# Attention over image quarters in fp32: where ScalarE's and VectorE's side work stands inside a slot

## The chip, the cores and the metric

One NeuronCore of a Trainium2 chip runs the whole program. The metric is the device time of one execution in microseconds (us), lower is better. Engines are named as in the profile: PE (TensorE; PEld is its weight load), ACT (ScalarE), DVE (VectorE), POOL (GpSimd), SP (SyncE, which issues all DMAs here).

## What is computed

The input x is 8 x 256 x 64 x 64 fp32. Each image is cut into 2 x 2 areas of 1024 tokens with 256 channels; each area has its own weights. Cut to what matters:

```python
qkv = einsum('balc,adc->bald', xa, W_in) + b_in          # a = area, l = token, c = 256
scores = einsum('balhd,bamhd->bahlm', q * scale, k)      # 8 heads of 32 channels, 1024 x 1024
attn = softmax(scores, axis=-1)
o = einsum('bahlm,bamhd->balhd', attn, v)
y = einsum('balc,adc->bald', o, W_out) + b_out + xa      # residual
y = (y - mu) * rsqrt(var + 1e-5) * gamma + beta          # over the 256 channels
```

## The kernel before

There are 32 (area, image) pairs. `turns` emits 34 turns (-1 to 32); in turn p the kernel runs the attention of pair p (CUR), the projections q, k, v of pair p+1 (NEXT), and the output projection and layer norm of pair p-1 (LAST).

**Slots.** A turn has 32 slots: 4 steps (4 heads and half of the queries each) of 8 key tiles. In a slot PE makes 4 score tiles (`scores`, L672, 128 x 512 into the two banks of ps_s) and 4 half tiles for the row maxima of three slots later (`max_half`, L687, ps_m). ACT takes the exponential of each score tile (`exps`, L521). DVE reduces two row maxima (`maximum`, L641). POOL adds the probabilities into `sums` (L444): four adds of 512 columns for a step's first key tile, two adds of 1024 columns for each of the next five. In odd slots PE ends with the probabilities-by-values products of two earlier slots (`weighted`, L700). Everything else is a "fill" (list FILL): after slot u (END) PE makes a projection (L765 q and k, L776 v, L746 output), a row sum (`rowsum`, L724 and L730, ends of slots 1, 9, 17, 25), a mean or a variance (L754), always into the one bank ps_x, so a fill waits until the fill before it was read (semaphore x_freed).

**Places.** Each engine's order is written out. ACT calls `others(turn, u, 0)`, then exponential 0, `others(.., 1)`, exponential 1, and so on to `others(.., 4)` behind exponential 3. DVE calls `others(.., 0)`, maximum 0, `others(.., 1)`, maximum 1, `others(.., 2)`. The tables of the diff give, as (slot, place), which half (t or m of the two halves of 128 channels) stands where:

- X_HIGH, X_LOW: x of the next pair is split into `x_hi` (ACT, L495) and `x_lo` = x - x_hi (DVE, L617). Both read `x_raw`, which is the tile `scratch`. The first projection that needs them stands in slot 6.
- CENTRE (DVE, L622, y - mean) and SQUARES (ACT, L499, into `scratch`, waits for the centred half); the variance matmul stands in slot 11.
- SPREAD (DVE, L604): the reciprocal root, which POOL makes (L415, L417) between step 1's and step 2's adds, is spread over columns; SP then sends it out by DMA into `scratch`.
- RESCALE (DVE, L625, y * root) and AFFINE (ACT, L502, gamma and beta, waits for the rescaled half); then y is stored.

**Who waits for whom.** PE's score tile 2 of a slot needs the slot's exponential 0 to be done (two banks of ps_s). PE's maxima tiles of a slot need the two maxima of the slot before. POOL's first adds need the exponentials of the slot's tiles one by one; later adds need two at a time. A slot's exponentials stand on ACT behind whatever the tables put ahead of them.

Of the kernel before, what the change touches and what calls it, by code (L numbers as in the profile page):

```python
# [81 lines left out]

EARLY = [slot - 1 for slot, where, _, _, _ in FILL if where == MID]

X_HIGH, X_LOW = {(1, 0): (0, 1)}, {(1, 0): (0, 1)}
CENTRE, SQUARES = {(8, 2): (0,), (9, 0): (1,)}, {(9, 0): (0,), (9, 4): (1,)}
SPREAD = (19, 2)
RESCALE, AFFINE = {(24, 2): (0,), (25, 0): (1,)}, {(25, 0): (0,), (25, 4): (1,)}

SPLIT_AT = {5: 1, 7: 2, 9: 3}  # L90

# [62 lines left out]
def build(nc, x, w_in, b_qk, b_v, w_out, b_out, gamma, beta, ident_in, out):  # L154
    with ExitStack() as ctx:
# [107 lines left out]
        def x_bank(turn, n):  # L263

            if turn.edge(-1):
                return (ps_x[:, :], ps_s[:, 0, :], ps_s[:, 1, :], ps_o[:, :])[n % 4]
            if turn.edge(PAIRS):
                return (ps_x[:, :], ps_m[:, 0, 0:HALF], ps_m[:, 0, HALF:TOKENS], ps_m[:, 1, 0:HALF])[n % 4]
            return ps_x[:, :]
# [179 lines left out]
        def _(act):  # L449
# [28 lines left out]
            def others(turn, u, place):  # L478
                p, last = turn.pair, turn.pair.plus(-1)
                for slot, where, kind, i, whose in turn.fill:  # L480
                    if kind == "maxrow" and (u, place) == (slot, 2 if where == MID else 0):
                        n = turn.filled(kind, i)
                        act.wait_ge(x_filled, n + 1)
                        if not turn.edge(-1):
                            act.wait_ge(crows_loaded, turn.whose(whose).at(N_CROWS, 32 * i))
                        act.activation(max_hi[:, :], x_bank(turn, n)[0:CHUNKS, 0:P], ACT.Copy).then_inc(max_hi_made, 1)
                    if kind == "mean" and (u, place) == (slot + 1, 0):
                        act.wait_ge(x_filled, turn.filled(kind, i) + 1)
                        act.activation(stat_q[:, :], x_bank(turn, turn.filled(kind, i))[:, 0:QUARTER], ACT.Copy).then_inc(x_freed, 1)
                if u > 0 and place == (0 if u - 1 in EARLY and not turn.edge(-1) else 2):  # L490
                    projected(turn, u - 1)
                if NEXT in turn.has:
                    for t in X_HIGH.get((u, place), ()):
                        act.wait_ge(x_loaded, p.plus(1).at(N_X, N_X))
                        act.activation(x_hi[:, t, :], x_raw[:, t, :], ACT.Copy).then_inc(x_hi_made, 1)  # L495
                if LAST in turn.has:
                    for m in SQUARES.get((u, place), ()):
                        act.wait_ge(centred, last.at(CT, CT if m else 1))
                        act.activation(stat_all if m else square, y[:, m, :], ACT.Square).then_inc(sq_done, 1)  # L499
                    for m in AFFINE.get((u, place), ()):  # L500
                        act.wait_ge(y_scaled, last.at(CT, m + 1))
                        act.activation(y[:, m, :], y[:, m, :], ACT.Identity, bias=gb[:, 1, m:m + 1],  # L502
                                       scale=gb[:, 0, m:m + 1]).then_inc(y_final, 1)
                if turn.edge(-1) and place == 4 and u in SPLIT_AT:
                    a = SPLIT_AT[u]
                    act.wait_ge(raw_loaded[a], 16)
                    act.activation(split[a][0].bitcast(F32R), raw[a], ACT.Copy).then_inc(split_hi, 1)
# [33 lines left out]
        def _(dve):  # L541
# [54 lines left out]
            def variance(turn, u, place):  # L596
                pair = turn.pair.plus(-1)
                for slot, _, kind, i, whose in turn.fill:
                    if kind == "var" and (u, place) == (slot + 1, 0):
                        dve.wait_ge(x_filled, turn.filled(kind, i) + 1)  # L600
                        dve.transpose(stat_v[:, :], x_bank(turn, turn.filled(kind, i))[:, 0:QUARTER]).then_inc(x_freed, 1)
                if (u, place) == SPREAD:
                    dve.wait_ge(rstd_done, pair.at(1, 1))
                    dve.transpose(stat_q[:, :], spread(rstd_col[:, :])).then_inc(rstd_spread, 1)  # L604

            def others(turn, u, place):
                last, nxt = turn.pair.plus(-1), turn.pair.plus(1)
                projected(turn, u, place)
                for slot, where, kind, i, whose in turn.fill:
                    if kind == "maxrow" and (u, place) == (slot, 1 if where == MID else 0):  # L610
                        dve.wait_ge(max_hi_made, turn.whose(whose).at(STEPS, i + 1))
                        dve.tensor_tensor(max_lo[:, :], x_bank(turn, turn.filled(kind, i))[0:CHUNKS, 0:P],
                                          max_hi[:, :].bitcast(F32), ALU.subtract).then_inc(x_freed, 1)
                if NEXT in turn.has:
                    for t in X_LOW.get((u, place), ()):
                        dve.wait_ge(x_hi_made, nxt.at(CT, t + 1))
                        dve.tensor_tensor(x_lo[:, t, :], x_raw[:, t, :], x_hi[:, t, :].bitcast(F32), ALU.subtract  # L617
                                          ).then_inc(x_lo_made, 1)
                if LAST in turn.has:
                    for m in CENTRE.get((u, place), ()):  # L620
                        dve.wait_ge(stat_loaded, last.at(N_STAT, N_STAT // 2))
                        dve.tensor_tensor(y[:, m, :], y[:, m, :], stat_all, ALU.subtract).then_inc(centred, 1)  # L622
                    for m in RESCALE.get((u, place), ()):
                        dve.wait_ge(stat_loaded, last.at(N_STAT, N_STAT))
                        dve.tensor_tensor(y[:, m, :], y[:, m, :], stat_all, ALU.mult).then_inc(y_scaled, 1)  # L625
                row_sums(turn, u, place)
                if LAST in turn.has:
                    variance(turn, u, place)
                if turn.edge(-1) and place == 2 and u in SPLIT_AT:
                    a = SPLIT_AT[u]  # L630
                    dve.wait_ge(split_hi, a)
                    dve.tensor_tensor(split[a][1].bitcast(F32R), raw[a], split[a][0], ALU.subtract
                                      ).then_inc(split_lo, 1)
# [10 lines left out]
            def emit(turn):  # L644
                for u in range(SLOTS):
                    others(turn, u, 0)
                    maximum(turn, u, 0)
                    others(turn, u, 1)
                    maximum(turn, u, 1)
                    others(turn, u, 2)  # L650
# [203 lines left out]
```

## Time and profile before

| | |
|---|---|
| time, median of 3 runs | 4356.31 us (4356.12 to 4357.57) |
| the profiled execution | 4360.04 us, its span 4358.2 us |
| mean granted PE clock | 0.987 of full |
| busy: PE, POOL, DVE, ACT | 96%, 86%, 74%, 62% of the span |
| chain that ended last | PE 84%, DVE 8%, ACT 4%, issue 3% |

The busy shares of PE and POOL are means over the whole span; the rows of a single slot, further down, tell who waits for whom there. The 32 turns with attention repeat nearly the same picture.

### The profile page before, as it was taken

To read this page: it belongs to the slowest core of one execution; us is meant where nothing else is said; L and a number is where in the kernel's file an instruction comes from. 1 tells how busy PE (TensorE), PEld (TensorE's weight loads), DVE (VectorE), ACT (ScalarE), POOL (GpSimd) and SP (SyncE) were. 2 spreads that over 40 slices of the span, in tenths; PEclk is the share of its full clock that TensorE was granted. 3 is DMA by queue.
4 is the path that set the end of the run, shared out by engine and by line. 5 is a ranking of instruction groups with operands and counts; after the bars stand their busy time and mean duration, and the time that the engine had idled before them with its cause. 6 is when DMAs were issued, how large, how long until landed. Compare 5 with 4: busy or idle time off the path is not lost.

```text
span 4358.2 us, 62442 instructions
## 1 busy us (share of the span) xinstructions
PE 4170.6 (96%) x23200; PEld 2383.2 (55%) x23200; DVE 3226.4 (74%) x3333; ACT 2706.6 (62%) x4868; POOL 3733.1 (86%) x1865
## 2 busy tenths in 40 slices
PE   8999999999999999999999999999999999999996
PEld 5555555555555555555555555555555555555552
DVE  6777777777777777777777777777777777777774
ACT  3666666666666666666666666666666666666664
POOL 3988888888889888888888898888888888988886
PEclk8999999999999999999999999999999999999998
DMA  5323234323243232343332432323432324323221
GB/s 163 78 70 80 68 82 98 86 66 89 70 98 93 71 81 64 83 98 91 75 74 71 97 93 70 80 67 82 112 86 68 75 68 97 93 72 82 65 71 44
DMA packets 173198, 356.57 MB, mean 82 GB/s; under 512 B 32992, under 2 KB 72032, under 8 KB 172896
## 3 DMA queue, kind: packets, MB, share of 16 engines
q1 hardware_dynamic: 172896, 352.58, 33.2%
q8 instruction: 186, 3.05, 0.3%
q14 instruction: 116, 0.95, 0.1%
HBM read 77.21 MB, written 38.27 MB: 26 GB/s over the span
## 4 chain that ended last, share of the span: by engine, by line
PE 84%; DVE 8%; ACT 4%; issue 3%; DMA 0%; SPq 0%; ACTq 0%; POOLq 0%; POOL 0%; DVEq 0%
PE ps_s L672 23%; PE ps_o L700 22%; PE ps_m L687 18%; PE ps_x L765 6%; DVE row_neg L641 5%; PE ps_x L746 4%; PE ps_x L776 3%; PE ps_x L724 3%; PE ps_x L730 3%; ACT probs L521 2%; ACT x_hi L495 1%; PE ps_x L754 1%; DVE y L625 1%; DVE y L622 1%; DVE parts L558 1%
## 5 line engine op out<-in xcount | busy, mean ns | idle before, releaser
L521 ACT ACTIVATE probs<-ps_s 128x512 f32<-128x512 f32 x4096 | 2285.4, 598 | 1401.8 <-PE ps_s L672 1395.3
L444 POOL TENSOR_TENSOR sums<-sums,probs 128x1024 f32<-128x1024 f32 x1280 | 3006.9, 2386 | 135.7 <-ACT probs L521 135.7
L641 DVE TENSOR_REDUCE row_neg<-ps_m 128x1 f32<-128x1024 f32 x2048 | 2442.5, 1215 | 690.8 <-PE ps_m L687 678.3
L672 PE MATMUL ps_s<-q_stack,k_stack 98*128 98x512 f32 x4096 | 1603.7, 446 | 137.5 <-ACT probs L521 129.4
L672 PEld LDWEIGHTS ps_s<-q_stack,k_stack 98*128 98x128 f32 x4096 | 732.4, 188 | 882.1 <-ACT probs L521 446.7
L687 PE MATMUL ps_m<-k_stack,q_stack 96*128 96x512 f32 x4096 | 1138.1, 398 | 5.8 <-DVE row_neg L641 2.8
L444 POOL TENSOR_TENSOR sums<-probs 128x512 f32<-128x512 f32 x512 | 661.0, 1323 | 451.3 <-ACT probs L521 449.9
L700 PE MATMUL ps_o<-probs,v 128*32 128x512 f32 x8192 | 999.9, 606 | 0.0
L687 PEld LDWEIGHTS ps_m<-k_stack,q_stack 96*128 96x128 f32 x4096 | 768.8, 190 | 199.9 <-DVE row_neg L641 40.1
L700 PEld LDWEIGHTS ps_o<-probs,v 128*32 128x32 f32 x8192 | 215.7, 110 | 453.7 <-issue 407.9
L584 DVE STREAM_TRANSPOSE stat_t<-ps_x 128x512 f32<-128x512 f32 x127 | 91.0, 717 | 224.1 <-PE ps_x L730 224.1
L746 PE MATMUL ps_x<-attn,wo 128*128 128x512 f32 x500 | 253.5, 598 | 0.8 <-DVE attn L593 0.8
L558 DVE SCALAR_TENSOR_TENSOR parts<-ps_x,bqk,parts 128x512 fp32r<-128x512 f32 x250 | 185.5, 742 | 54.9 <-ACT parts L466 54.9
L765 PE MATMUL ps_x<-x_hi,w_hi 128*128 128x512 f32 x500 | 199.9, 400 | 12.0 <-DVE x_lo L617 12.0
L765 PE MATMUL ps_x<-x_lo,w_hi 128*128 128x512 f32 x500 | 198.6, 397 | 0.0
L765 PE MATMUL ps_x<-x_hi,w_lo 128*128 128x512 f32 x500 | 196.9, 394 | 0.0
L466 ACT ACTIVATE parts<-ps_x,bqk 128x512 fp32r<-128x512 f32 x250 | 172.6, 691 | 10.1 <-PE ps_x L765 6.9
L567 DVE SCALAR_TENSOR_TENSOR y<-ps_x,bias,y 128x512 f32<-128x512 f32 x125 | 93.2, 746 | 76.4 <-PE ps_x L746 76.4
L776 PE MATMUL ps_x<-w_hi,x_lo 128*128 128x256 f32 x500 | 141.0, 282 | 0.0
L776 PE MATMUL ps_x<-w_lo,x_hi 128*128 128x256 f32 x500 | 141.0, 282 | 0.0
L776 PE MATMUL ps_x<-w_hi,x_hi 128*128 128x256 f32 x500 | 140.9, 282 | 0.0
L746 PEld LDWEIGHTS ps_x<-attn,wo 128*128 128x128 f32 x500 | 92.4, 190 | 76.4 <-issue 65.2
(102 smaller groups left out, 2058.2 us busy)
## 6 DMA issues: line engine op xcount, KB each, us to landing
q_stack<-parts SPq DMA_DIRECT2D x256, 256.0 KB, 4.1
k_stack<-parts SPq DMA_DIRECT2D x256, 256.0 KB, 4.5
scratch<-in_x SPq DMA_DIRECT2D x32, 1024.0 KB, 5.1
q_stack<-parts SPq DMA_DIRECT2D x256, 128.0 KB, 4.4
k_stack<-parts SPq DMA_DIRECT2D x256, 128.0 KB, 4.0
y<-in_x SPq DMA_DIRECT2D x32, 1024.0 KB, 5.2
scratch<-stat_q SPq DMA_DIRECT2D x256, 128.0 KB, 2.7
out_y<-y SPq DMA_DIRECT2D x32, 1024.0 KB, 4.0
```

Source lines behind the costliest of these rows:

```text
L444: pool.tensor_tensor(acc, first, probs[:, u % PRING, cols], ALU.add).then_inc(summed, 1)
L466: act.activation(parts[:, qk, 0, half * HALF:(half + 1) * HALF], x_bank(turn, n), ACT.Identity, bias=bqk[:, 2 * g + qk:2 * g + qk + 1]).th ...
L521: act.activation(probs[:, u % PRING, j * HALF:(j + 1) * HALF], ps_s[:, j % 2, :], ACT.Exp, scale=SCALE).then_inc(exp_done, 1)
L558: dve.scalar_tensor_tensor(out=lo, in0=x_bank(turn, n), scalar=bqk[:, 2 * g + qk:2 * g + qk + 1], in1=hi.bitcast(F32), op0=ALU.add, op1=AL ...
L641: dve.tensor_reduce(row_neg[:, step % 2, c:c + 1], ps_m[:, c % 2, :], mybir.AxisListType.X, ALU.max, negate=True).then_inc(chunk_maxed, 1)
L672: pe.matmul(ps_s[:, j % 2, :], k_stack[0:ROWS, s // 2, j, t * P:(t + 1) * P], q_stack[0:ROWS, s // 2, s % 2, j, :], start=True, stop=True) ...
L687: ins = pe.matmul(ps_m[:, c % 2, mh * HALF:(mh + 1) * HALF], q_stack[0:QROWS, g, step % 2, j, lt * P:(lt + 1) * P], k_stack[0:QROWS, g, j, ...
L700: ins = pe.matmul(ps_o[DH * j:DH * (j + 1), :], v[:, parity, t, h * DH:(h + 1) * DH], probs[:, u % PRING, j * HALF:(j + 1) * HALF], start= ...
L724: ins = pe.matmul(bank[DH * j:DH * (j + 1), :], ones[:, :], probs[:, t % PRING, j * HALF:(j + 1) * HALF], start=(t == ADDS[i] + 1), stop=F ...
L746: ins = pe.matmul(bank, wo[:, t, m * P:(m + 1) * P], attn[:, t, half * HALF:(half + 1) * HALF], start=(t == 0), stop=(t == CT - 1))
L765: ins = pe.matmul(bank, wt[:, t, col:col + P], xt[:, t, half * HALF:(half + 1) * HALF], start=(t == 0 and k == 0), stop=(t == CT - 1 and k ...
L776: ins = pe.matmul(bank[:, place * CHANNELS:(place + 1) * CHANNELS], xt[:, t, kt * P:(kt + 1) * P], wt[:, t, 2 * CHANNELS:3 * CHANNELS], st ...
```

## The change

Only numbers of places move, and a table of its own keeps the first turn's split of x where it was.

```diff
-X_HIGH, X_LOW = {(1, 0): (0, 1)}, {(1, 0): (0, 1)}
-CENTRE, SQUARES = {(8, 2): (0,), (9, 0): (1,)}, {(9, 0): (0,), (9, 4): (1,)}
-SPREAD = (19, 2)
-RESCALE, AFFINE = {(24, 2): (0,), (25, 0): (1,)}, {(25, 0): (0,), (25, 4): (1,)}
+X_HIGH, X_LOW = {(1, 4): (0, 1)}, {(1, 2): (0,), (3, 2): (1,)}
+
+X_FIRST = {(0, 0): (0, 1)}
+CENTRE, SQUARES = {(8, 2): (0,), (9, 2): (1,)}, {(9, 4): (0, 1)}
+SPREAD = (17, 2)
+RESCALE, AFFINE = {(24, 2): (0,), (25, 2): (1,)}, {(25, 4): (0, 1)}
...
-                    for t in X_HIGH.get((u, place), ()):
+                    for t in (X_FIRST if turn.edge(-1) else X_HIGH).get((u, place), ()):
...
-                    for t in X_LOW.get((u, place), ()):
+                    for t in (X_FIRST if turn.edge(-1) else X_LOW).get((u, place), ()):
```

On ACT, around slots 1 and 9 of a turn (probs is an exponential, x_hi the high part, scratch<-y a square, the first parts and stat_q and v are fills of slots 0 to 8). Before:

```order
L495 ACTIVATE x_hi<-scratch 128x1024 x2
L521 ACTIVATE probs<-ps_s 128x512 x18
L486 ACTIVATE max_hi<-ps_x 16x128
...
L475 ACTIVATE v<-ps_x 128x256
L521 ACTIVATE probs<-ps_s 128x512 x6
L499 ACTIVATE scratch<-y 128x1024
L521 ACTIVATE probs<-ps_s 128x512 x2
L466 ACTIVATE parts<-ps_x,bqk 128x512
L521 ACTIVATE probs<-ps_s 128x512 x2
L499 ACTIVATE scratch<-y 128x1024
```

Now, with lines two further down:

```order
L497 ACTIVATE x_hi<-scratch 128x1024 x2
L523 ACTIVATE probs<-ps_s 128x512 x14
L488 ACTIVATE max_hi<-ps_x 16x128
...
L477 ACTIVATE v<-ps_x 128x256
L523 ACTIVATE probs<-ps_s 128x512 x8
L468 ACTIVATE parts<-ps_x,bqk 128x512
L523 ACTIVATE probs<-ps_s 128x512 x2
L501 ACTIVATE scratch<-y 128x1024 x2
```

The two high parts moved behind the four exponentials of slot 1, and both squares now stand together behind the last exponential of slot 9, ahead of those of slot 10. Slot 25 changes in the same way, with y<-y,gb in place of the squares.

On DVE, slots 1 to 3 of a turn (y<-ps_x is the residual add that frees ps_x, stat_t reads the row sums and frees ps_x, row_neg is a maximum). Before:

```order
L567 SCALAR_TENSOR_TENSOR y<-ps_x,bias,y 128x512
L617 TENSOR_TENSOR x_lo<-scratch,x_hi 128x1024 x2
L641 TENSOR_REDUCE row_neg<-ps_m 128x1 x2
L584 STREAM_TRANSPOSE stat_t<-ps_x 128x512
...
L567 SCALAR_TENSOR_TENSOR y<-ps_x,bias,y 128x512
L641 TENSOR_REDUCE row_neg<-ps_m 128x1 x2
L567 SCALAR_TENSOR_TENSOR y<-ps_x,bias,y 128x512
```

Now:

```order
L569 SCALAR_TENSOR_TENSOR y<-ps_x,bias,y 128x512
L643 TENSOR_REDUCE row_neg<-ps_m 128x1 x2
L619 TENSOR_TENSOR x_lo<-scratch,x_hi 128x1024
L586 STREAM_TRANSPOSE stat_t<-ps_x 128x512
...
L569 SCALAR_TENSOR_TENSOR y<-ps_x,bias,y 128x512
L643 TENSOR_REDUCE row_neg<-ps_m 128x1 x2
L619 TENSOR_TENSOR x_lo<-scratch,x_hi 128x1024
L569 SCALAR_TENSOR_TENSOR y<-ps_x,bias,y 128x512
```

The two low parts stood together ahead of slot 1's maxima; now one stands behind those maxima and ahead of stat_t, the other behind slot 3's maxima and ahead of the next residual add.

On DVE, slots 8 to 10 (y<-y,scratch is the centring). Before:

```order
L622 TENSOR_TENSOR y<-y,scratch 128x1024 x2
L641 TENSOR_REDUCE row_neg<-ps_m 128x1
L558 SCALAR_TENSOR_TENSOR parts<-ps_x,bqk,parts 128x512
L641 TENSOR_REDUCE row_neg<-ps_m 128x1
L584 STREAM_TRANSPOSE stat_t<-ps_x 128x512
```

Now:

```order
L624 TENSOR_TENSOR y<-y,scratch 128x1024
L643 TENSOR_REDUCE row_neg<-ps_m 128x1
L560 SCALAR_TENSOR_TENSOR parts<-ps_x,bqk,parts 128x512
L643 TENSOR_REDUCE row_neg<-ps_m 128x1
L624 TENSOR_TENSOR y<-y,scratch 128x1024
L586 STREAM_TRANSPOSE stat_t<-ps_x 128x512
```

The second half's centring moved from ahead of slot 9's maxima to behind them; the rescaling in slot 25 moves alike. PE's, POOL's and SP's orders are unchanged.

## Rows read from the trace of the kernel before

**Rows 1.** Timeline, PE, slots 1 to 4 of turn 8: start, length, operation, [idle before].

```profile
1127.65 1.03 PE L672 MATMUL ps_s<-q_stack,k_stack 98*128 98x512 f32 x2
1130.42 0.99 PE L672 MATMUL ps_s<-q_stack,k_stack 98*128 98x512 f32 x2 [0.81 <-ACT probs L521]
1131.35 1.92 PE L700 MATMUL ps_o<-probs,v 128*32 128x512 f32 x16
...
1134.91 0.73 PE L672 MATMUL ps_s<-q_stack,k_stack 98*128 98x512 f32 x2
...
1136.63 1.02 PE L746 MATMUL ps_x<-attn,wo 128*128 128x512 f32 x2
...
1138.17 1.03 PE L672 MATMUL ps_s<-q_stack,k_stack 98*128 98x512 f32 x2
1139.05 1.09 PE L687 MATMUL ps_m<-k_stack,q_stack 96*128 96x512 f32 x4
...
1140.58 1.92 PE L700 MATMUL ps_o<-probs,v 128*32 128x512 f32 x16
...
1143.86 1.03 PE L672 MATMUL ps_s<-q_stack,k_stack 98*128 98x512 f32 x2
...
1145.88 1.02 PE L746 MATMUL ps_x<-attn,wo 128*128 128x512 f32 x2
```

**Rows 2.** Timeline, ACT, slots 1 and 3 of turn 8.

```profile
1127.89 2.00 ACT L495 ACTIVATE x_hi<-scratch 128x1024 fp32r<-128x1024 f32 x2
...
1139.01 1.08 ACT L521 ACTIVATE probs<-ps_s 128x512 f32<-128x512 f32 x2 [0.50 <-PE ps_s L672]
1140.40 1.08 ACT L521 ACTIVATE probs<-ps_s 128x512 f32<-128x512 f32 x2 [0.30 <-PE ps_s L672]
```

**Rows 3.** Timeline, POOL, slots 1 and 2 of turn 8.

```profile
1130.51 5.68 POOL L444 TENSOR_TENSOR sums<-probs 128x512 f32<-128x512 f32 x4 [3.02 <-ACT probs L521]
1136.61 11.69 POOL L444 TENSOR_TENSOR sums<-sums,probs 128x1024 f32<-128x1024 f32 x5 [0.42 <-ACT probs L521]
```

**Rows 4.** Timeline, DVE, slots 1 to 3 of turn 8.

```profile
1128.26 0.75 DVE L567 SCALAR_TENSOR_TENSOR y<-ps_x,bias,y 128x512 f32<-128x512 f32 x1 [0.28 <-PE ps_x L746]
1128.97 2.36 DVE L617 TENSOR_TENSOR x_lo<-scratch,x_hi 128x1024 fp32r<-128x1024 f32 x2
...
1135.05 0.72 DVE L584 STREAM_TRANSPOSE stat_t<-ps_x 128x512 f32<-128x512 f32 x1 [1.46 <-PE ps_x L730]
...
1137.91 1.19 DVE L641 TENSOR_REDUCE row_neg<-ps_m 128x1 f32<-128x1024 f32 x1
...
1140.27 2.35 DVE L641 TENSOR_REDUCE row_neg<-ps_m 128x1 f32<-128x1024 f32 x2
```

**Rows 5.** Timeline, PE, slots 9 to 11 of turn 8.

```profile
1162.84 0.65 PE L672 MATMUL ps_s<-q_stack,k_stack 98*128 98x512 f32 x2
...
1165.83 0.98 PE L672 MATMUL ps_s<-q_stack,k_stack 98*128 98x512 f32 x2 [1.40 <-ACT probs L521]
1166.74 1.92 PE L700 MATMUL ps_o<-probs,v 128*32 128x512 f32 x16
...
1171.81 0.40 PE L672 MATMUL ps_s<-q_stack,k_stack 98*128 98x512 f32 x1
...
1173.68 0.65 PE L672 MATMUL ps_s<-q_stack,k_stack 98*128 98x512 f32 x2
...
1175.68 1.06 PE L700 MATMUL ps_o<-probs,v 128*32 128x512 f32 x8
```

**Rows 6.** Timeline, DVE, slot 9 of turn 8.

```profile
1162.98 2.35 DVE L622 TENSOR_TENSOR y<-y,scratch 128x1024 f32<-128x1024 f32 x2
```

**Rows 7.** Timeline, POOL, slot 9 of turn 8.

```profile
1165.92 5.01 POOL L444 TENSOR_TENSOR sums<-probs 128x512 f32<-128x512 f32 x4 [5.89 <-ACT probs L521]
```

**Rows 8.** Timeline, PE, slot 25 of turn 8.

```profile
1230.59 0.99 PE L672 MATMUL ps_s<-q_stack,k_stack 98*128 98x512 f32 x2 [1.59 <-ACT probs L521]
```

**Rows 9.** Timeline, DVE, slot 24 of turn 31, the last with attention.

```profile
4273.44 15.23 DVE L625 TENSOR_TENSOR y<-y,scratch 128x1024 f32<-128x1024 f32 x2 [0.20 <-DMA scratch<-stat_q]
```

**Rows 10.** Timeline, POOL, ahead of slot 25 of turn 31.

```profile
4270.18 16.28 POOL L444 TENSOR_TENSOR sums<-sums,probs 128x1024 f32<-128x1024 f32 x7
```

**Rows 11.** Sums by stretch, slot 25 of turn 7: length, busy time by engine, granted clock.

```profile
1096.36:1100.65 4.29, 4.29 (x22) 1.31 (x26) 2.34 (x3) 3.11 (x5) 4.20 (x4) 0.60 0.78 269
```

## The prediction, made before the changed kernel ran

> **What bounds the kernel now.** The table of the page gives the chain that ended last as 84% PE, so the first view is PE's timeline of one whole turn, read for idle time. Turn 8 is taken, because PE's clock is whole in it. PE has only three larger idle stretches there, each ahead of the third score tile of an odd slot and each put down to ACT's exponential: 0.81 us in slot 1 [rows 1], 1.40 in slot 9 [rows 5], 1.59 in slot 25 [rows 8]. All times with a plus below are us after the slot's first score row. What ACT does there is the second view: in slot 1 two high parts, 2.00 us, stand ahead of the exponentials [rows 2]; in slots 9 and 25 a square or an affine step waits for DVE. The third view is DVE and POOL side by side. POOL's adds and DVE's operations with two SBUF inputs (x_lo, centring, rescaling) meet nowhere in turn 8 but once: POOL's first four adds of a step take 5.01 us in slot 9 [rows 7] and 5.68 in slot 1 [rows 3], where the first was due at 1130.51 while DVE's two x_lo ran until 1128.97 + 2.36 = 1131.33 [rows 4]. The step before ended earlier, and POOL was waiting (3.02 and 5.89 us idle ahead of those adds [rows 3, 7]): today's places put these DVE operations into POOL's pauses.
>
> There is one place where DVE comes second. In turn 31 a rescaling starts at 4273.44; the two take 15.23 us together [rows 9], where two x_lo of the same size take 2.36 [rows 4]. POOL runs seven adds without a pause until 4270.18 + 16.28 = 4286.46 [rows 10]. The DVE row ends at 4288.67, so its second operation (half of 2.36, some 1.2) began near 4287.5: the first ended about 1.1 after POOL's last add. Six borders between POOL adds passed without DVE getting in. I read: a DVE operation with two SBUF inputs that arrives during POOL's adds waits until POOL pauses, then takes 1.1 us.
>
> The Trainium skill, page "SBUF — State Buffer", section "Who interferes with whom", says that such a DVE instruction contends with a GpSimd instruction that reads SBUF, and that issue order decides who blocks. By that alone the wait could end with the add in progress; the rows of turn 31 go further than the page, and the sum goes by the rows.
>
> **Slot 1: high parts behind the exponentials.** Before, `weighted` starts at +3.70; slot 3, whose front is alike (an output projection ahead of it), has it at +2.41 [rows 1]. So moving ACT's 2.00 us frees 1.29. From `weighted` to the next slot are 3.56 (1134.91 - 1131.35), so slot 2 starts at +5.97 instead of +7.26. By slot 3's rows ACT has its exponentials at +0.84 to +1.92 and +2.23 to +3.31 [rows 2]; the high parts follow, to +4.3 and +5.3, ahead of slot 2's first exponential. They cost nothing.
>
> **Slot 1: x_lo behind the maxima.** The first x_lo may start when its high part is there, +4.35. POOL starts its four adds behind the first exponential, near +1.5, and they run 5.01 us [rows 7], to +6.5, with no pause, as each exponential is done before its add. The next add needs slot 2's second exponential; it came 1.70 after slot 2's start before [rows 1, 3], so now at +7.67. That is a pause of 1.2: x_lo gets in at +6.5 and ends at +7.6. Behind it DVE has stat_t (0.72 [rows 4]), wanted at +5.97 + 0.14 = +6.1, which frees ps_x: it ends at +8.3. PE's output projection wants the bank 1.72 into slot 2, at +7.69: PE waits 0.65 to 0.7. Slot 3 (3.26 after slot 2's start) then starts at +9.9 instead of +10.52. DVE's second maximum of slot 2 ends 4.05 after stat_t starts (1137.91 + 1.19 - 1135.05 [rows 4]), +11.65; PE's tile for slot 3's second maximum is wanted at +9.9 + 0.88 + 0.46 = +11.25 [rows 1]: 0.4 more. Slot 4 (5.69 after slot 3's start) starts at +16.0; before, +16.21. Of the 1.29 won, 0.2 are left.
>
> **Slot 3: the second x_lo.** From stat_t's start to the end of slot 3's maxima DVE works 7.57 without a gap (1135.05 to 1142.62 [rows 4]), so this x_lo asks at +15.2. POOL's adds of 1024 columns take 2.34 each (11.69 / 5 [rows 3]); two key tiles from +7.67 end at +17.0. The next add needs slot 4's second exponential, 1.9 into the slot (its first two end 0.84 + 1.08 in, by slot 3 [rows 2]): +17.9. So there is a pause of 0.9, x_lo runs from +17.0 to +18.1, and the residual add behind it (0.75 [rows 4]) frees ps_x at +18.85. PE wants it for the fourth output projection at +16.0 + 2.02 = +18.0 and gets it at +18.9. Before it came at +18.23 [rows 1]. So the whole of step 0 is **0.67 us slower**, and nothing later in it has slack to win that back.
>
> **Slot 9: squares and centring.** `weighted` comes at +3.90 before and at +2.00 in slot 11 (1175.68 - 1173.68), so 1.90 are freed [rows 5]; slot 10 starts at +2.00 + 3.56 = +5.56 and its third score tile is wanted at 8.97 - 1.90 = +7.07. The first centring stays at +0.14 to +1.36 [rows 6], in POOL's pause. Then DVE has a maximum, the low part of a projection and a maximum (1.2, 0.75, 1.2) and asks for the second centring at +4.3. POOL's four adds start at the first centring's end and run to +6.2 (1.36 + 5.01 less the overlap). So the centring ends at +7.3. ACT's second square waits for it and takes about 1.05 (a high part of the same size takes 1.0 [rows 2]), to +8.35; slot 10's first exponential stands behind it and takes 0.6, to +8.95. PE's third score tile then starts at +9.0; before it was at 1171.81 - 1162.84 = +8.97 [rows 5]. The 1.90 come back in full: **0**. POOL can't keep DVE out longer here, since its next add needs an exponential that is itself behind the square.
>
> **Slot 25** is the same with affine steps; these are longer by what its idle time is longer, 1.59 to 1.40 [rows 5, 8], before and after: **0**.
>
> **SPREAD.** POOL's root is made between step 1 and step 2. stat_q has one SBUF input; in slot 17 DVE idles ahead of stat_t (1.46 in the like slot [rows 4]), which covers it, and what reads the result comes eight slots later. 0; if the root were late, DVE's stat_t and with it ps_x would be late by that.
>
> **Sum.** The output projections, on which the price of x_lo hangs, stand in 30 turns beside a split of x: 30 x 0.67 = 20. The first and last turns I leave within 2. The profiled execution took 4360.04, so 4380 for a like one; it lay 3.7 above the median of the runs, so 4376. The clock: after an idle stretch like slot 25's it is sometimes halved for a while; in one such stretch it was 0.60 over 4.29 us [rows 11], at most 1.7 us lost. PE now idles in slot 10 and 26 as long as in 9 and 25 before, so I take this as unchanged, and widen by 10 to each side.
>
> **Rivals.**
> 1. *Forecast, 4376* (own range 4348 to 4405, half a microsecond per turn to either side and the clock): chance 0.72: 0.53 slower by over 9 us, 0.16 within 9, 0.03 faster.
> 2. *DVE gets in at the next border between POOL adds, 4237.* Slot 9's centring would start at +5.0 and end at +6.1, the square at +7.15, the exponential at +7.7: PE waits 0.65 of 1.90, wins 1.25; slot 25 likewise some 1.3. The first x_lo ends at +6.4 and stat_t at +7.1, in time for +7.69; the second starts by +14.7 and is done before its residual add is due. Wins 1.27. So 30 x 1.27 + 31 x 2.6 = 119. For it speaks only that a border is a chance; against it the six borders of rows 9 and 10. Decided by whether DVE's operation ends before POOL's pause. With no blocking at all 1.29 + 1.90 + 2.1 per turn, 4195. Together 0.14.
> 3. *No pause for the second x_lo, 4446.* If slot 4's second exponential is done before POOL's +17.0 (margin 0.9), POOL goes on for one add, 2.34, until it needs the fourth exponential, whose score tile stands on PE behind the blocked projection. 30 x (0.67 + 2.34) = 90. Chance 0.14.
>
> **Numbers.** A measurement here tells about 0.2%, 9 us, from no change. Slower by more: 0.53 of case 1 and all of case 3, 0.67. Same, 4348 to 4365: 0.16. Faster: case 2 and 0.03 of case 1, 0.17. The range 4330 to 4430 leaves out case 2 and the far half of 3.
>
> **What the changed profile would show.** L619, L624 and L627 (x_lo, centring, rescaling) with rows near 3 for both x_lo and for the second centring and rescaling, 1.2 for their first halves; POOL without its 0.68 in slot 1; PE's idle time gone from slots 1, 9 and 25 and standing in 10 and 26, 1.7 to 1.9 each, and in slots 2 to 4, up to 0.9 each. The first step that could fail is the reading of turn 31: if none lasts over 2.4, case 2 holds; if some last 4 or more, case 3.

## The result and the profile after

| | before | changed |
|---|---|---|
| time, median of 6 runs | 4356.59 us (4355.72 to 4357.57) | 4233.12 us (4229.62 to 4238.28) |
| ratio, 95% interval | | 0.9717 (0.9704 to 0.9729) |
| span of the profiled execution, granted clock | 4358.2, 0.987 | 4231.6, 0.990 |

The kernel became 2.8% faster. I had forecast 4376; the time is near that of rival 2 of the prediction, 4237. The lines of the page of the changed kernel that moved (line numbers are two higher than before):

```profile
PE 4131.3 (98%) x23200; PEld 2379.5 (56%) x23200; DVE 3307.9 (78%) x3333; ACT 2709.2 (64%) x4868; POOL 3839.7 (91%) x1865
...
L446 POOL TENSOR_TENSOR sums<-probs 128x512 f32<-128x512 f32 x512 | 738.1, 1472 | 244.8 <-ACT probs L523 244.7
...
L619 DVE TENSOR_TENSOR x_lo<-scratch,x_hi 128x1024 fp32r<-128x1024 f32 x64 | 137.8, 2155 | 13.0 <-ACT x_hi L497 13.0
```

An x_lo row now lasts 2155 ns in the mean where a pair took 2.36 us [rows 4]: nearly half of each row is waiting. POOL's first adds last 1472 ns in the mean, 1323 before, since in steps 0, 1 and 3 one of the four now waits for DVE (undisturbed, four take 5.01 us [rows 7]).

**Slots 1 to 4 of the same turn.** Timelines of the changed kernel, of PE, DVE and POOL in turn:

```profile
1095.79 1.03 PE L674 MATMUL ps_s<-q_stack,k_stack 98*128 98x512 f32 x2
...
1098.20 1.92 PE L702 MATMUL ps_o<-probs,v 128*32 128x512 f32 x16
...
1101.77 0.73 PE L674 MATMUL ps_s<-q_stack,k_stack 98*128 98x512 f32 x2
...
1105.05 1.03 PE L674 MATMUL ps_s<-q_stack,k_stack 98*128 98x512 f32 x2
...
1110.73 1.03 PE L674 MATMUL ps_s<-q_stack,k_stack 98*128 98x512 f32 x2
```

```profile
1100.08 2.17 DVE L619 TENSOR_TENSOR x_lo<-scratch,x_hi 128x1024 fp32r<-128x1024 f32 x1 [0.39 <-ACT x_hi L497]
1102.16 0.70 DVE L586 STREAM_TRANSPOSE stat_t<-ps_x 128x512 f32<-128x512 f32 x1
...
1109.39 2.19 DVE L619 TENSOR_TENSOR x_lo<-scratch,x_hi 128x1024 fp32r<-128x1024 f32 x1
1111.51 0.74 DVE L569 SCALAR_TENSOR_TENSOR y<-ps_x,bias,y 128x512 f32<-128x512 f32 x1
```

```profile
1097.37 6.02 POOL L446 TENSOR_TENSOR sums<-probs 128x512 f32<-128x512 f32 x4 [1.49 <-ACT probs L523]
1103.47 15.03 POOL L446 TENSOR_TENSOR sums<-sums,probs 128x1024 f32<-128x1024 f32 x6
```

`weighted` stands at +2.41 (1098.20 - 1095.79) and slot 2 at +5.98, as forecast. Both x_lo arrive while POOL adds, and each got in at the end of the add in progress: it takes 1.2 by itself, so it began near 1101.1 and 1110.4, in the middle of POOL's rows. POOL's six adds last 15.03 where six of 2.34 [rows 3] would last 14.0. stat_t starts at +6.37 and PE's output projection finds its bank free: PE's timeline shows no idle time from slot 1 to 4. Slots 2 and 3 keep their 3.28 and 5.68 (3.26 and 5.69 before, [rows 1]).

**Slots 9 and 10.** PE, DVE and ACT:

```profile
1129.71 0.65 PE L674 MATMUL ps_s<-q_stack,k_stack 98*128 98x512 f32 x2
...
1135.27 0.73 PE L674 MATMUL ps_s<-q_stack,k_stack 98*128 98x512 f32 x2
...
1137.42 0.50 PE L674 MATMUL ps_s<-q_stack,k_stack 98*128 98x512 f32 x1 [0.49 <-ACT probs L523]
...
1139.39 0.65 PE L674 MATMUL ps_s<-q_stack,k_stack 98*128 98x512 f32 x2
```

```profile
1129.86 1.22 DVE L624 TENSOR_TENSOR y<-y,scratch 128x1024 f32<-128x1024 f32 x1
...
1133.91 1.88 DVE L624 TENSOR_TENSOR y<-y,scratch 128x1024 f32<-128x1024 f32 x1
```

```profile
1135.82 1.06 ACT L501 ACTIVATE scratch<-y 128x1024 f32<-128x1024 f32 x1 [2.10 <-DVE y L624]
1136.79 1.76 ACT L523 ACTIVATE probs<-ps_s 128x512 f32<-128x512 f32 x3
```

The second centring ends at 1135.79, +6.1, where the forecast had +7.3. So ACT's square and exponential are 1.2 earlier than forecast, and PE waits 0.49, where it waited 1.40 before [rows 5]. Slots 9 and 10 take 9.68 (1139.39 - 1129.71) instead of 10.84 [rows 5]. Slot 26 has its wait likewise, 0.66 for slot 25's 1.59 [rows 8]:

```profile
1201.04 0.50 PE L674 MATMUL ps_s<-q_stack,k_stack 98*128 98x512 f32 x1 [0.66 <-ACT probs L523]
```

**The account.** By the median over turns, slot 1 went from 7.25 to 5.98, slots 9 and 10 together from 10.85 to 9.68, slots 25 and 26 from 11.00 to 9.85: 3.59 a turn. A turn takes 129.17 instead of 132.75; thirty of these make 107. Before, nine stretches of 3.41 us had PE at half clock, one in turn 1 and from turn 3 on one every fourth turn, behind the idle stretch of slot 9 or slot 25; a turn with one was 1.46 longer. Eight lie in turns 1 to 30, where the changed kernel has none: 12. The other 7 of 126.6 lie ahead of turn 1 and behind turn 30.

### The profile page after: what moved, and what is told of

The parts are those of the page before. It is cut to its first block, busy times and chain, and to the rows that moved or that the text cites. A ratio compares the mean times of both kernels' runs of the same rounds, so it can differ in the third digit from the quotient of the medians.

```text
span 4231.6 us, 62442 instructions
## 1 busy us (share of the span) xinstructions
PE 4131.3 (98%) x23200; PEld 2379.5 (56%) x23200; DVE 3307.9 (78%) x3333; ACT 2709.2 (64%) x4868; POOL 3839.7 (91%) x1865
## 4 chain that ended last, share of the span: by engine, by line
PE 81%; DVE 9%; POOL 3%; ACT 3%; issue 2%; DMA 0%; SPq 0%; POOLq 0%; ACTq 0%; DVEq 0%
PE ps_s L674 22%; PE ps_o L702 20%; PE ps_m L689 18%; PE ps_x L767 7%; PE ps_x L748 5%; DVE row_neg L643 5%; POOL sums L446 3%; PE ps_x L778 3%; ACT probs L523 2%; DVE y L624 2%; PE ps_x L726 1%; PE ps_x L732 1%; PE ps_x L756 1%; DVE parts L560 1%; DVE inv_sum L591 1%
## 5 line engine op out<-in xcount | busy, mean ns | idle before, releaser
L446 POOL TENSOR_TENSOR sums<-sums,probs 128x1024 f32<-128x1024 f32 x1280 | 3037.4, 2412 | 107.6 <-ACT probs L523 105.3
L674 PE MATMUL ps_s<-q_stack,k_stack 98*128 98x512 f32 x4096 | 1581.8, 443 | 50.4 <-ACT probs L523 42.1
L446 POOL TENSOR_TENSOR sums<-probs 128x512 f32<-128x512 f32 x512 | 738.1, 1472 | 244.8 <-ACT probs L523 244.7
L560 DVE SCALAR_TENSOR_TENSOR parts<-ps_x,bqk,parts 128x512 fp32r<-128x512 f32 x250 | 185.9, 744 | 25.4 <-ACT parts L468 25.4
L619 DVE TENSOR_TENSOR x_lo<-scratch,x_hi 128x1024 fp32r<-128x1024 f32 x64 | 137.8, 2155 | 13.0 <-ACT x_hi L497 13.0
L726 PE MATMUL ps_x<-probs,ones 128*32 128x512 f32 x1016 | 133.1, 596 | 0.0
```

The lines of the kernel that those rows point to most:

```text
L446: pool.tensor_tensor(acc, first, probs[:, u % PRING, cols], ALU.add).then_inc(summed, 1)
L560: dve.scalar_tensor_tensor(out=lo, in0=x_bank(turn, n), scalar=bqk[:, 2 * g + qk:2 * g + qk + 1], in1=hi.bitcast(F32), op0=ALU.add, op1=AL ...
L674: pe.matmul(ps_s[:, j % 2, :], k_stack[0:ROWS, s // 2, j, t * P:(t + 1) * P], q_stack[0:ROWS, s // 2, s % 2, j, :], start=True, stop=True) ...
L726: ins = pe.matmul(bank[DH * j:DH * (j + 1), :], ones[:, :], probs[:, t % PRING, j * HALF:(j + 1) * HALF], start=(t == ADDS[i] + 1), stop=F ...
```

## Experiments

**Parts alone.** First the split of x by itself (the edit against the kernel before, its two code lines left out; the lines without a sign stay):

```diff
-X_HIGH, X_LOW = {(1, 0): (0, 1)}, {(1, 0): (0, 1)}
+X_HIGH, X_LOW = {(1, 4): (0, 1)}, {(1, 2): (0,), (3, 2): (1,)}
+X_FIRST = {(0, 0): (0, 1)}
 CENTRE, SQUARES = {(8, 2): (0,), (9, 0): (1,)}, {(9, 0): (0,), (9, 4): (1,)}
 RESCALE, AFFINE = {(24, 2): (0,), (25, 0): (1,)}, {(25, 0): (0,), (25, 4): (1,)}
```

> Only the split of x moves (X_HIGH, X_LOW, X_FIRST); centring, squares, rescaling, affine step and SPREAD stay as before. Border theory (a DVE operation with two SBUF inputs gets in at the next border between POOL adds): slot 1 gets shorter by 1.27 us in 30 turns and slots 2 to 4 stay, some 38 us, 4318. Pause theory (it waits until POOL pauses, the recorded forecast's step): 0.67 us slower per turn, 4376. Both leave PE's idle of 1.40 and 1.59 us in slots 9 and 25 and so the stretches of half clock behind them.

Measured: 4353.81 (4352.38 to 4354.71), ratio 0.9988 (0.9978 to 0.9998). Slot 1 took 5.97 in every turn, as the border theory has it, but the time is not its 4318: it is nearly that of before. Sums over three stretches of slot 9 (length, PE, PEld, DVE, ACT, POOL busy, granted clock), and PE's timeline there:

```profile
1155.50:1159.50 4.00, 2.58 (x13) 1.38 (x15) 3.60 (x5) 2.70 (x6) 0.98 (x1) 1.00 0.00 0
1159.50:1163.50 4.00, 4.00 (x24) 1.01 (x22) 1.86 (x2) 1.87 (x3) 4.00 (x4) 0.57 0.00 0
1163.50:1164.70 1.20, 1.20 (x13) 0.21 (x5) 0.00 (x0) 0.00 (x0) 0.00 (x0) 1.00 0.00 0
```

```profile
1158.43 0.99 PE L674 MATMUL ps_s<-q_stack,k_stack 98*128 98x512 f32 x2 [1.42 <-ACT probs L523]
1159.36 3.28 PE L702 MATMUL ps_o<-probs,v 128*32 128x512 f32 x16
```

Behind the idle stretch of 1.42, PE ran 3.41 us at half clock (1.2 GHz), here in every turn from 2 to 31; `weighted` lasts 3.28 instead of 1.92 and slot 9 9.18 instead of 7.48. Before, the same idle stretch, 1.40 to 1.41, was followed by full clock in 27 of turns 1 to 30, turn 8 [rows 5] among them, and by half clock in turns 1, 19 and 27. So 1.27 was won and 1.70 lost in each turn, less the stretches of before that are gone. In the changed kernel the part is worth its 1.27: it is 36.6 us faster than the next run, which lacks this part. That run has the layer norm's part by itself, with the old split of x and the old SPREAD:

> Only centring, squares, rescaling and affine step move; the split of x and SPREAD stay. Border theory: slots 9+10 and 25+26 shorter by 1.17 and 1.15 us in 31 turns, 72 us, and with idle stretches of 0.5 and 0.7 us in place of 1.4 and 1.6 the nine stretches of half clock (some 1.5 us each) go, 13 us: 4271. If the clock's part is no part of the gain: 4284. Pause theory: no change, 4356.

Measured: 4269.69 (4268.10 to 4271.37), 0.9799 (0.9784 to 0.9813), as expected; slots 9 and 10 take 5.56 + 4.13, 25 and 26 5.58 + 4.26, and no stretch at half clock lies in turns 1 to 30. This part carries 87 of the 123. Then SPREAD at its old place (19, 2) in the changed kernel:

> The changed kernel with SPREAD back in slot 19. Its 0.42 us stand in DVE's slack in both places and nothing waits for the result: 4233, no difference. Rival: it frees slots 18 to 20, where PE idles 0.2 us for a maximum, and slot 19 or 20 gets longer by 0.2 to 0.4: 4240 to 4245.

Measured: 4234.88 (4231.52 to 4235.69), 0.9712 (0.9698 to 0.9727): no difference, so moving SPREAD is worth nothing.

**What the late DVE operation costs.** With DVE's second operations back ahead of the maxima and ACT's still last:

```diff
-CENTRE, SQUARES = {(8, 2): (0,), (9, 2): (1,)}, {(9, 4): (0, 1)}
+CENTRE, SQUARES = {(8, 2): (0,), (9, 0): (1,)}, {(9, 4): (0, 1)}
-RESCALE, AFFINE = {(24, 2): (0,), (25, 2): (1,)}, {(25, 4): (0, 1)}
+RESCALE, AFFINE = {(24, 2): (0,), (25, 0): (1,)}, {(25, 4): (0, 1)}
```

> The changed kernel with the second centring and rescaling back ahead of slot 9's and 25's maxima (as before the change), squares and affine steps still behind the last exponential. If the remaining PE idle of slots 10 and 26 (0.49 and 0.66 us) is ACT waiting for a DVE operation that stands behind POOL's adds, it goes and 31 x 1.15 = 36 us are won: 4197. Rival: POOL, busy for 91% now, starts its step about 1.2 us later and becomes the bound, then its root comes late to SPREAD in slot 17 and 4215 to 4235 result.

Measured: 4285.39 (4283.79 to 4289.49), 0.9836 (0.9822 to 0.9851): neither. DVE, POOL and PE in slot 9:

```profile
1146.27 3.45 DVE L624 TENSOR_TENSOR y<-y,scratch 128x1024 f32<-128x1024 f32 x2
```

```profile
1147.29 6.03 POOL L446 TENSOR_TENSOR sums<-probs 128x512 f32<-128x512 f32 x4 [2.94 <-ACT probs L523]
```

```profile
1151.56 0.64 PE L726 MATMUL ps_x<-probs,ones 128*32 128x512 f32 x4 [1.53 <-DVE parts L560]
```

Before, ACT's exponential was held by the square, so POOL had not started and the two centrings ran back to back (2.35, [rows 6]). With ACT free, POOL's first add gets between them, DVE's fill read (L560) comes late, and PE idles 1.53 in slot 9 and 1.49 in slot 25. Yet no stretch at half clock lies in turns 1 to 30 of this run, so idle stretches of this length need not bring one. In the other direction, both x_lo together, `X_LOW = {(3, 2): (0, 1)}`:

> The changed kernel with both low parts behind slot 3's maxima, back to back, while POOL adds without a pause. Border theory, DVE keeping the port for both: residual add 1.2 us later, 0.8 us per turn lost, 4257; POOL taking one add between them: 3.1 us per turn, 4326. Queue theory (what held DVE for 14 us in turn 31 was that two such operations stood directly behind each other): the first x_lo waits over several adds, its row lasts 5 us or more, and the time is above 4380.

Measured: 4389.44 (4386.65 to 4389.74), 1.0072 (1.0057 to 1.0087). DVE and POOL:

```profile
1147.28 5.52 DVE L619 TENSOR_TENSOR x_lo<-scratch,x_hi 128x1024 fp32r<-128x1024 f32 x2
```

```profile
1141.36 13.64 POOL L446 TENSOR_TENSOR sums<-sums,probs 128x1024 f32<-128x1024 f32 x5 [1.08 <-ACT probs L523]
```

The two rows are 2.20 and 3.39: DVE gets in, POOL takes one add, DVE gets in again. No row lasts 5 us, so the queue theory fails although the time is above its 4380. PE idles 2.73 in slot 4, and the clock is halved behind it in every turn, which the 4326 for this case left out. That the change has its x_lo apart is worth 156 us, the clock's part included.

**When does DVE get in?** A program that computes nothing of the reference: POOL adds 128 x 1024 back to back, and a DVE subtraction of 128 x 1024 arrives in the second add of each phase, with 0 to 6 more adds queued.

> A small program that computes nothing of the reference: POOL adds 1024 columns again and again, with the same semaphore waits as in the kernel, and in twelve phases a DVE operation with two SBUF inputs arrives while the second add of the phase runs, with 0, 1, 2, 3, 4, 6 further adds already released behind it (then the same again); POOL pauses at the end of a phase. Border theory: the DVE row lasts the same, up to 3.4 us, whenever at least one add is ahead. Pause theory: it grows by 2.35 us with each add ahead, 1.2 to 3.4 up to about 17 us. Last-add theory (DVE gets in ahead of the last released add, which is the case in all turns but 31): the same for 0 and 1 ahead, then it grows by 2.35 each.

The first two and the last of twelve rows, and one of POOL's:

```profile
12.05 3.27 DVE L66 TENSOR_TENSOR left<-left,right 128x1024 f32<-128x1024 f32 x1 [12.05 <-POOL acc L55]
17.77 3.34 DVE L66 TENSOR_TENSOR left<-left,right 128x1024 f32<-128x1024 f32 x1 [2.45 <-POOL acc L55]
...
133.41 3.35 DVE L66 TENSOR_TENSOR left<-left,right 128x1024 f32<-128x1024 f32 x1 [11.41 <-POOL acc L55]
```

```profile
15.39 69.23 POOL L55 TENSOR_TENSOR acc<-acc,term 128x1024 f32<-128x1024 f32 x28 [1.16 <-DVE left L66]
```

All twelve wait only for the add in progress. POOL doesn't pause between phases, since DVE is done before a phase with adds left ends: it ran these 28 adds in one stretch, and DVE got in up to 47.6 us into such a stretch with adds still to come. But a rescaling in the middle of step 2 does not:

```diff
-RESCALE, AFFINE = {(24, 2): (0,), (25, 2): (1,)}, {(25, 4): (0, 1)}
+RESCALE, AFFINE = {(20, 2): (0,), (22, 2): (1,)}, {(21, 4): (0,), (23, 4): (1,)}
```

> The changed kernel with rescaling in slots 20 and 22 and affine steps behind slots 21 and 23, in the middle of POOL's adds, when it has two to four released adds ahead of it. Border theory: each rescaling waits 2.4 us at most, DVE has slack there, slot 26's 0.66 us of PE's idle go: 4213. Last-add or pause theory: the rescaling of slot 22 waits for most of the rest of the step, PE runs out of maxima, over 3 us a turn: above 4320, with rows of 5 us or more in every turn.

Measured: 4531.12 (4529.49 to 4531.43), 1.0392 (1.0377 to 1.0408). DVE, POOL and PE of one turn:

```profile
2078.98 10.06 DVE L627 TENSOR_TENSOR y<-y,scratch 128x1024 f32<-128x1024 f32 x1 [0.57 <-DMA scratch<-stat_q]
```

```profile
2069.27 18.68 POOL L446 TENSOR_TENSOR sums<-sums,probs 128x1024 f32<-128x1024 f32 x8 [1.17 <-ACT probs L523]
```

```profile
2090.22 2.54 PE L689 MATMUL ps_m<-k_stack,q_stack 96*128 96x512 f32 x4 [7.16 <-DVE row_neg L643]
```

Here the reading of turn 31 [rows 9, 10] holds in every turn: DVE waits until POOL runs dry at 2087.95 and ends 1.09 later; PE idles 7.2. Further runs ask what decides. The second probe varies the operation (subtraction, product, addition), the kernel's own tiles, and how far into the add DVE arrives; it computes nothing of the reference:

> The small program again (it computes nothing of the reference), now with the kernel's own tiles at their own addresses: in each phase one DVE operation arrives during the second of six released POOL adds: y half 0 or 1 less or times the statistic, x_lo, a product, a difference or a sum elsewhere, arriving at once or one or two transposes (0.7 us each) later; then again against adds of 512 columns. In the kernel's traces every x_lo and centring (subtractions) got in at the next border, and every rescaling (a product) that met adds of 1024 columns waited for POOL's pause, 10 to 20 us. Operation theory: products last about 10 us, subtractions 3.4 at most, whatever the tile. Tile theory: the rows of y half 0 are long, with subtraction too. Arrival theory: the rows of one arrival time are long for every kind. If all are short, what holds the product in the kernel lies outside these two engines' instructions.

Measured: every row is short: 3.35, 2.71 or 1.97 for arrival 0.07, 0.71 or 1.45 into the add, whatever the operation and the tiles, and 2.27 with adds of 512. The third probe puts the arrival later in series of 14 adds (nothing of the reference either):

> The small program (it computes nothing of the reference) with runs of 14 released POOL adds of 1024 columns; the product y half 0 arrives during the 2nd, 5th, 8th or 11th add of a run, with and without a power operation of 128x8 on POOL ahead of the run, as the kernel's root stands ahead of step 2. Late-run theory (POOL gets ahead of itself the longer it runs): short rows for the 2nd add, long ones (until the run ends: up to 22, 15, 8 us) for the 5th, 8th and 11th. Root theory: long rows in the phases with the power operation, at all places. Neither: all rows 3.4 us.

Measured, the first four of 16 rows:

```profile
31.15 3.27 DVE L140 TENSOR_TENSOR y<-y,scratch 128x1024 f32<-128x1024 f32 x1 [31.15 <-POOL sums L130]
71.08 24.01 DVE L140 TENSOR_TENSOR y<-y,scratch 128x1024 f32<-128x1024 f32 x1 [36.66 <-POOL sums L130]
111.31 3.35 DVE L140 TENSOR_TENSOR y<-y,scratch 128x1024 f32<-128x1024 f32 x1 [16.22 <-POOL sums L130]
151.31 10.23 DVE L140 TENSOR_TENSOR y<-y,scratch 128x1024 f32<-128x1024 f32 x1 [36.66 <-POOL sums L130]
```

Short for arrival in the 2nd and 8th add, to the end of the series in the 5th and 11th, alike in four repeats; POOL's root ahead changes nothing. In the kernel, a useless DVE subtraction of 128 columns behind the maxima of slots 4, 12, 20 and 28 (the output is unchanged; the kernel is the fastest one below):

> The fastest kernel so far (4182) with one extra, useless DVE subtraction of two SBUF inputs, 128 columns (0.2 us when free), behind the maxima of slots 4, 12, 20 and 28 of each turn, in the middle of each step's adds. If what holds DVE belongs to the operation (the rescaling), all four last at most 2.4 us. If it belongs to step 2 (the root), slot 20's alone is long, 5 to 10 us. If it belongs to how far POOL is behind its exponentials (released adds ahead), 12, 20 and 28 are long alike and 4 is short. Time: each long row costs PE as much as slot 22 of the kernel with the rescaling in mid step, up to 10 us per turn and place; all short, under 10 us in all.

Measured: 5168.58 in one execution. Its own work is a fraction of a microsecond, its rows 1.79 behind slot 4 but 11.29, 12.10 and 7.47 behind slots 12, 20 and 28: the wait belongs neither to the rescaling nor to step 2. The next probe has the arrival in every place:

> Nothing of the reference is computed. POOL runs 35 series of back-to-back additions of 128 x 1024, 14 in a series (12 series), 13 (11 series), and 14 again in a scrambled order (12 series), and pauses between series until DVE's product of 128 x 1024 (both inputs in SBUF) is done; in each series the product may start behind another addition, so that it arrives in the 2nd, 3rd ... 13th. Late-run theory (only the first additions behind a pause let it in): rows of about 3.3 us for arrival in the 2nd and 3rd, and for a later one a row that reaches to the end of the series, 2.33 us for each addition left and 1.1 more, so 26 us for the 4th and 3.3 for the last but one. Alternation theory (the previous probe: 3.3 us in the 2nd and 8th, 24 in the 5th, 10.2 in the 11th): rows of 3.3 us for every even place and rows to the end for every odd one in series of 14. If it is the half of the sum that the addition works on, the series of 13 have short rows at even places in every second series and at odd places in the others; if it is the place, they are as in the series of 14. If how long DVE had idled decides, the scrambled series gives another list of short places than the ordered one. A period of three (2, 5, 8, 11) can't be told by the previous probe and would show as a pattern of its own.

Measured, rows 23 to 26 of 35, and POOL's first row of adds:

```profile
760.31 3.35 DVE L137 TENSOR_TENSOR y<-y,scratch 128x1024 f32<-128x1024 f32 x1 [29.79 <-POOL sums L127]
793.45 3.35 DVE L137 TENSOR_TENSOR y<-y,scratch 128x1024 f32<-128x1024 f32 x1 [29.79 <-POOL sums L127]
805.91 3.35 DVE L137 TENSOR_TENSOR y<-y,scratch 128x1024 f32<-128x1024 f32 x1 [9.12 <-POOL sums L127]
852.83 12.53 DVE L137 TENSOR_TENSOR y<-y,scratch 128x1024 f32<-128x1024 f32 x1 [43.57 <-POOL sums L127]
```

```profile
28.96 835.32 POOL L127 TENSOR_TENSOR sums<-sums,probs 128x1024 f32<-128x1024 f32 x353 [28.52 <-DMA sums<-in_x]
```

In the ordered series (2nd to 13th of 14 adds, then 2nd to 12th of 13) all 23 rows are 3.3. In the scrambled one arrivals in the 2nd to 7th and the 13th add are short and all five in the 8th to 12th are long. Place in the series, parity and column half are out, and so is the time since POOL's last pause by itself: POOL ran the first 353 adds without one, and 25 rows in them are short. In all four probes up to here a row was short where up to 32.1 us had passed since DVE's last such operation, and long from 36.7 on. That bound doesn't hold in the kernels (e12's rows behind slots 12 and 28 are long 12.3 and 10.3 us after the last). There, over all 1240 such rows of the kernels before e14 that arrive inside POOL's work, rows were short up to 7.2 us after POOL's last pause or DVE's last such operation, whichever was later, and long from 9.0 on. Both orderings were found in runs already made, so each got a test. One adds to the kernel of e7 the useless subtraction, behind slot 19's maxima:

> The rescalings of slots 20 and 22 (the kernel in which the first one waits over four POOL additions, 10.4 us, and which takes 4531 us), and besides, behind the maxima of slot 19, a useless DVE subtraction of 128 columns with two SBUF inputs, which changes nothing of the result. In all kernels run so far, 1240 such DVE rows that arrive during POOL's work, the row is short where at most 7.2 us have passed since POOL's last pause or since the end of the last such DVE instruction, whichever is later, and long where it is 9.0 or more. Age theory (this interval decides): the useless subtraction arrives about 6 us after POOL's pause and gets in at the next border (row of 0.2 to 2.5 us); the rescaling comes 2 to 4 us later and now gets in at the next border too, row of 1.3 to 3.5 us; slot 22 loses its 7.3 us of idle time and the kernel takes 4200 to 4260 us. Place theory (what decides belongs to slot 20: its operands, the DMA that it waited for, POOL's position in the step): the rescaling's row stays at 10 us and the kernel at 4530 or above. If the useless subtraction is itself long, 8 us or more, the bound lies lower than 7.2 in this place.

Measured: 4521.15 (4482.70 to 4540.49), 1.0362 (1.0302 to 1.0422). In two turns that follow each other:

```profile
2075.72 1.95 DVE L635 TENSOR_TENSOR spare_out<-spare_in 128x128 f32<-128x128 f32 x1
...
2080.86 2.50 DVE L632 TENSOR_TENSOR y<-y,scratch 128x1024 f32<-128x1024 f32 x1 [0.93 <-DMA scratch<-stat_q]
...
2205.43 11.20 DVE L635 TENSOR_TENSOR spare_out<-spare_in 128x128 f32<-128x128 f32 x1
```

This is the most telling run. In all 30 turns the subtraction arrives 0.58 into the third long add, 5.3 behind POOL's last pause and 38.9 behind DVE's last such operation, to 0.1 us; it waits 11.2 in 25 of them and gets in at the next border in 5. The age theory falls (long at 5.3), and so does every rule on places and on intervals of a tenth of a microsecond. The trace's nanoseconds do tell the turns apart: in all five short ones the subtraction arrives 580 ns into the add, which lasts 2374 ns behind one of 2384; in the other 25 it arrives at 581 to 583, in an add of 2372 or 2377 behind one of 2382 or 2388. Whether so small a difference decides, or only goes with what does, no run tests. In the five turns where it got in, the first rescaling, 2.2 to 3.2 later, lasted 1.2 to 3.1 each time instead of e7's 10, so slot 20 itself isn't the cause either. In two of the five the second rescaling was then long, 9.0. The other test has DVE busy between its products (nothing of the reference is computed):

> Nothing of the reference is computed. Series of 14 POOL additions of 128 x 1024, a DVE product of 128 x 1024 with two SBUF inputs arriving in the 2nd to the 13th of them, as in the sweep before, in which DVE idled between the products and all rows with at most 32.1 us of idle time were 3.35 us. Here DVE is busy from the series' start until the product: in the first 12 series with transposes of 128 x 512 from SBUF, in the last 12 with maxima over 128 x 1024 from PSUM, as in the kernel. Idle theory (only the time since the last such product counts, with the bound at 32 to 37 us whatever DVE does in between): all rows stay at 3.35. Busy theory (the kernel's bound of 7.2 to 9.0 us comes from DVE's own work in between, which uses up its turns): short rows up to the 3rd or 4th addition and rows to the end of the series behind it, 24 us for the 5th and 10.2 for the 11th, in one of the halves or in both.

Measured: 23 of 24 rows are 3.35; one, the third, is 26.3. It came 32.1 us after DVE's last such operation, as 20 of the short rows did, so here too like intervals go both ways. DVE's work in between doesn't by itself make the probe behave like the kernels.

**A faster version.** The second affine step goes behind slot 27's exponentials:

```diff
-RESCALE, AFFINE = {(24, 2): (0,), (25, 2): (1,)}, {(25, 4): (0, 1)}
+RESCALE, AFFINE = {(24, 2): (0,), (25, 2): (1,)}, {(25, 4): (0,), (27, 4): (1,)}
```

> The changed kernel with the second affine step behind slot 27's last exponential instead of slot 25's. Slot 26's remaining idle of 0.66 us of PE is ACT holding the exponentials until DVE's second rescaling got past POOL's adds; it should go, 31 x 0.66 = 20 us: 4213. Rival: the store and the reload of y, which start two slots later, now end after slot 0 wants y, and 4233 or more results.

Measured: 4208.55 (4207.16 to 4212.86), 0.9655 (0.9638 to 0.9671). Slot 26 is 3.37 and without idle time. Then the second centring stands between the two maxima, `CENTRE = {(8, 2): (0,), (9, 1): (1,)}`, so that the square is done before slot 10:

> The changed kernel with the second affine step in slot 27 (4208.5 measured) and the second centring ahead of slot 9's second maximum instead of behind it. It then asks one POOL add of 512 columns (1.25 us) earlier, the square ends before slot 10's first exponential is due, and slot 10's remaining 0.75 us against PE's own pace go: 31 x 0.75 = 23 us, 4185. Rival: slot 10's second maximum tile now waits for slot 9's second maximum, or POOL becomes the bound of step 1, and 4200 to 4209 result.

Measured: **4182.09** (4181.22 to 4183.40), 0.9600 (0.9584 to 0.9616), faster than both kernels. The second centring in DVE's timeline, and the page's busy times:

```profile
1120.12 1.78 DVE L624 TENSOR_TENSOR y<-y,scratch 128x1024 f32<-128x1024 f32 x1
```

```profile
PE 4110.2 (98%) x23200; PEld 2379.2 (57%) x23200; DVE 3303.8 (79%) x3333; ACT 2714.0 (65%) x4868; POOL 3839.2 (92%) x1865
```

PE idles 0.44 of a turn's 127.49 there. The place is early in POOL's four first adds, and the row was short in every turn.

## Why the prediction was wrong

- **The failed step is the reading of turn 31**: "a DVE operation with two SBUF inputs that arrives during POOL's adds waits until POOL pauses". It was drawn from one row. In the changed kernel the four moved operations have rows of at most 2.8 us in all 31 turns; only turn 31's first rescaling is long again (14.72 at 4147.52). The count was wrong too: the rescaling arrived in the second of the seven adds [rows 9, 10], so five borders passed, not six. The Trainium skill, page "SBUF — State Buffer", section "Who interferes with whom", has one instruction block the other, with issue order deciding. The four new places agree with it (2.17 and 1.88 above), turn 31 and e7 go further. I let the row outweigh the page in all places alike; it showed that such a wait exists, not that it always comes.
- **Slot 1, freed 1.29**: right, 1.27. **x_lo, +0.7, +0.4 and +0.9 in slots 2 to 4**: all three are 0, since the first x_lo ended at 1102.25 (+6.5) instead of +7.6 and the second at 1111.58 (+15.8) instead of +18.1. The step's 0.67 loss was a gain of 1.27.
- **Slots 9 and 25, 0 each**: -1.17 and -1.15. The chain (centring, square, exponential) was right and its start 1.2 too late. That PE's idle time would move to slots 10 and 26 was right, its size of 1.7 to 1.9 was 0.49 and 0.66.
- **SPREAD 0**: right (e8).
- **Clock unchanged**: wrong by 12. I held that idle time of the same length would stay. It became shorter, and the half-clock stretches went. That they went because of this isn't shown: e3 has idle stretches of 1.53 and 1.49 and none either, and e1, with 1.42, has one in each turn from 2 on.
- **Rival 2's arithmetic**, 119 for the turns, met 119.5 in turns 1 to 30, but 12 of these are the clock's, which it didn't have; its slots 9 and 25 were 0.1 to 0.15 each too good, 9 in all. That its time comes so close is in part luck; the mechanism, entry at the next border, is what the moved operations show. My evidence for its weight was short: I counted the lost borders as so many observations, while they are one outcome.
- **Still open**: what decides between the next border and the end of POOL's run. Shown are both outcomes for arrivals that agree to a few nanoseconds (e14). No rule was found in the operation, the tiles and tenths of the add (e9), the root (e11), place, parity and half of the columns (e13), the time since POOL's pause or DVE's last such operation (e14), and DVE's work in between (e15). A dependence on a few nanoseconds, for which e14's two groups leave room, is untested.

## What to carry to other kernels

Side work on ACT goes behind a slot's last exponential, and most of PE's idle time of 0.8 to 1.6 goes with it (0 to 0.66 is left here); that is worth more than its length where the clock would be halved behind it. A DVE operation with two SBUF inputs may stand in POOL's adds if it comes soon behind POOL's pause and alone: the moved ones got in, at most 7.2 us behind POOL's pause or DVE's last such operation, but e14's subtraction, at 5.3, was long in 25 of 30 turns. So read each place over all turns, because deeper in POOL's run the same arrival cost nothing in some turns and 10 us in others. A stall read from one row gives a price, but not how often it is paid: bring a rate from other rows, or give both cases like weight.

## What the runs showed of the hardware

- A blocked DVE operation of 1.2 us ended 1.09 behind POOL's add (e7's 2089.04 and 2087.95), and POOL's next add was then longer by as much: 3.3 instead of 2.33 (e5). When it lost, it mostly lost every border to the end of POOL's run: 10.06 (e7), 12.10 (e12), 26.3 (e15). In turn 31 of the changed kernel it got in without a pause, at 4161.15, where POOL passes from a step's last long add to the next step's first short one:

```profile
4137.82 23.33 POOL L446 TENSOR_TENSOR sums<-sums,probs 128x1024 f32<-128x1024 f32 x10
4161.09 6.95 POOL L446 TENSOR_TENSOR sums<-probs 128x512 f32<-128x512 f32 x4
```

- Whether half clock follows an idle stretch isn't told by its length: in slot 9, 1.42 was followed by it in each of turns 2 to 31 of e1 (turns of 133.13), 1.40 to 1.41 in 3 of turns 1 to 30 before (turns of 132.75), and 1.53 in none of them in e3 (turns of 130.87).
